# A graph layer on one core: windows over the sorted edges planned by a price per tile and slot

### Which function is being tuned?

```python
def edge_nn(x, W, b):
    h = relu(x @ W.T + b)
    return relu(h @ W.T + b)
S = layernorm(x)[src]
msgs = where(rel == r, edge_nn(S, W_rel[r], b_rel[r]), msgs)      # for both r
agg = segment_sum(msgs, dst, num_segments=3125)
i, f, g, o = split(agg @ W_ih.T + b_ih + b_hh)
hn = sigmoid(o) * tanh(sigmoid(i) * tanh(g))
x = x + W3(relu(W2(relu(W1(hn)))))
# then a feed-forward layer on the better half of the nodes, by a learned weight
x = x + ffn(layernorm(x))
```

### Which lines change?

One line of `windows()` changes, the cost by which the partition of the 393 counted tiles into groups is chosen:

```diff
@@ windows() @@
             for m in range(1, min(16, TH - t) + 1):
                 k = slots_for(t, m)
                 if k <= WIDE:
-                    ways.append((best[t + m][0] + k + 1.0, m, k))
+                    ways.append((best[t + m][0] + k * (0.084 + 0.0209 * m) + 0.3, m, k))
             best[t] = min(ways)
```

### What did one profiled run look like?

The page is one execution under the profiler, slowest core; times in us unless marked ns, Lnnn a source line. Parts: engine busy times, 40 slices in busy tenths (PEclk is TensorE's granted clock), DMA queues, the critical chain, the costliest instruction groups (busy, mean ns, idle before and its releaser), DMA issues.

```text
span 811.5 us, 9028 instructions
## 1 busy us (share of the span) xinstructions
PE 713.5 (88%) x2917; PEld 428.3 (53%) x2917; DVE 443.0 (55%) x1548; ACT 241.8 (30%) x406; POOL 430.7 (53%) x764
## 2 busy tenths in 40 slices
PE   2989995668799998998995799999999999889986
PEld 1666682124355554454662355656656466357655
DVE  6749679998878886661322502504226316115275
ACT  1343440111322333343121243232433233231601
POOL 5000004787777777776667767765427777763000
PEclk9999996999999999999998699999999999989999
DMA  9211113222233332333453333332213323331004
GB/s 265 80 53 51 55 66 97 72 81 79 76 92 91 92 102 76 92 94 89 128 195 97 92 92 103 89 93 70 61 32 92 104 84 100 96 91 53 1 0 159
DMA packets 39367, 71.67 MB, mean 88 GB/s; under 512 B 8447, under 2 KB 25872, under 8 KB 39312
## 3 DMA queue, kind: packets, MB, share of 16 engines
q0 software_dynamic: 19200, 52.45, 22.4%
q1 hardware_dynamic: 19296, 17.77, 6.8%
q10 hardware_dynamic: 816, 0.79, 0.4%
HBM read 61.23 MB, written 9.75 MB: 87 GB/s over the span
## 4 chain that ended last, share of the span: by engine, by line
PE 60%; DVE 15%; POOL 13%; issue 5%; DMA 4%; ACT 1%; SPq 0%; DVEq 0%; POOLq 0%
PE BIG L1150 19%; POOL ring L941 12%; PE SM L1233 10%; PE AG L1336 6%; PE BIG L1109 6%; PE SM L1317 6%; DVE oh_row L1651 5%; DMA ring<-message_table,rowT 3%; DVE oh_key L1641 3%; PE SM L1120 3%; PE AG L1120 3%; PE BIG L1187 2%; PE BIG L1304 2%; PE BIG L1090 2%; PE SM L1208 2%
## 5 line engine op out<-in xcount | busy, mean ns | idle before, releaser
L941 POOL DMA_INDIRECT ring<-message_table,rowT x400 | 409.0, 1023 | 269.6 <-DMA message_table<-late 118.0
L1336 PE MATMUL AG<-ring,onehot 128*128 128x512 f16 x400 | 105.0, 395 | 25.6 <-DMA ring<-message_table,rowT 25.1
L1233 PE MATMUL SM<-half_b,late 128*128 128x256 f32 x400 | 94.0, 382 | 0.9 <-ACT late L1060 0.6
L1233 PEld LDWEIGHTS SM<-half_b,late 128*128 128x128 f32 x400 | 74.4, 190 | 18.4 <-issue 5.7
L1651 DVE TENSOR_SCALAR oh_row<-iota,lists 128x128 f16<-128x128 f16 x393 | 78.1, 274 | 10.8 <-PE BIG L1304 10.7
L1336 PEld LDWEIGHTS AG<-ring,onehot 128*128 128x128 f16 x400 | 44.2, 116 | 73.1 <-DMA ring<-message_table,rowT 23.8
L1304 PE MATMUL BIG<-oh_key,oh_row 128*128 128x500 f16 (+5 forms) x225 | 65.3, 371 | 19.5 <-DVE oh_row L1651 18.3
L1150 PE MATMUL BIG<-fT,half_a 128*128 128x512 f32 (+1 forms) x192 | 81.6, 580 | 0.0
L1641 DVE TENSOR_SCALAR oh_key<-iota,lists 128x500 f16<-128x500 f16 (+5 forms) x225 | 67.5, 346 | 20.2 <-PE BIG L1304 19.8
L1150 PE MATMUL BIG<-half_b,half_a 128*128 128x512 f32 (+2 forms) x200 | 73.0, 521 | 0.5 <-ACT half_b L1030 0.5
L1014 ACT ACTIVATE half_a<-BIG 128x500 f16<-128x500 f32 (+5 forms) x69 | 37.0, 547 | 114.5 <-PE BIG L1304 112.6
(11 more groups left out here) (199 smaller groups left out, 828.7 us busy)
## 6 DMA issues: line engine op xcount, KB each, us to landing
ring<-message_table,rowT POOLq DMA_INDIRECT x400, 2.8
message_table<-late SPq DMA_DIRECT2D x10, 512.0 KB, 3.5
out<-X SPq DMA_DIRECT2D x24, 128.0 KB
X<-in_x SPq DMA_DIRECT2D x4, 512.0 KB, 6.1
half_a<-in_f SPq DMA_DIRECT2D x1, 1024.0 KB, 5.5
half_b<-in_f SPq DMA_DIRECT2D x1, 1024.0 KB, 10.1
message_table<-late SPq DMA_DIRECT2D x2, 384.0 KB, 2.9
half_a<-in_w_ih_t SPq DMA_DIRECT2D x1, 768.0 KB, 4.1
```

The lines of the kernel that those rows point to most:

```text
L941: nc.gpsimd.indirect_dma_start(ring[:, to * W:(to + 1) * W], None, table, bass.IndirectOffsetOnAxis(ap=rowT[:, t:t + 1], axis=0)).then_inc ...
L1233: last = nc.tensor.matmul(bank, hidden_of(s)[:, c, j * P:(j + 1) * P], F2[:, c, :], start=(c == 0), stop=(c == HC - 1))
L1336: mm = nc.tensor.matmul(AG[w % 2][:, :], hot[:, :, i], ring[:, to:to + W], start=(c == FIRST_OF[w] and i == lo), stop=(c == LAST_OF[w] and ...
```

### How fast was the old version?

| | us |
|---|---|
| median of 3 runs | 810.4 (809.53 to 812.89) |
| the profiled execution | 813.29 |
| its span, first to last instruction | 811.5 |
| PE busy | 713.5 |
| DVE busy | 443.0 |
| POOL busy | 430.7 |
| ACT busy | 241.8 |

### What was expected?

POOL's gather queue, delayed by DVE's masks, was taken as the bound. Gather savings of 3.8 us to 190 us and 1.0 us to 230 us make 4.8; 810.4 less 4.8 gives 805.6 us, range 802.4 to 807.9.

### What happened to the run time?

The kernel now needs 1.2% less time.

The changed kernel takes 800.31 us (median of 4 runs, 798.33 to 801.04) where the kernel before, run beside it, takes 810.3 us (809.53 to 812.89). The ratio is 0.9884, with a 95% interval of 0.9855 to 0.9913: 1.2% faster, 10.0 us. Forecast were 805.6 us, 4.8 us faster, with a band of 802.4 to 807.9 us around it; the measured time lies outside that band. 800.4 us was the figure of rival 2, "the gathers go almost free", to which the prediction gave a chance of 0.08.

A forecast was written before the change was run, and what follows sets the result against it.

The forecast's parts named there:

- rival 2: First-stage gathers pass almost free beside masks of 3 to 7 slots: 10 us gained, 800.4 us; chance 0.08.
- What bounds the kernel: POOL's gather queue, delayed by DVE's masks, sets the visit at 446.64 us; the remaining 364 us follow from it.
- DVE's saving: Narrower key masks save DVE 5.0 us in the first stage and 1.4 us after, 6.5 us in all.
- The evictions, the small operations and the memsets: Thirteen more evictions (2.2 us of ACT), 18 small DVE operations (1.4 us), nine memsets: all hidden behind waits, costing nothing.
- 0.80 x (13.2 − 8.5) = 3.8 us: First stage, to 190 us: modelled gather losses at old less new mask widths, scaled to the measured excess; 3.8 us saved.
- 1.0 us: Gathers from 190 to 230 us: a quarter of their excess of some 4.0 us is saved.
- the run of keys less 0.56 us: Loss of one gather per mask group: four key masks' time less 0.56 us; 0.48 at ten slots, 0.32 at seven.
- Rival 1: Nothing moves: PE's waits hide savings and POOL's gathers hardly shrink; 0 to 2.5 us gained, 808 to 810.4 us; chance 0.20.
- Rival 4: Slower: with shorter key runs, first-stage gathers miss their gap and take 2.2 us each; +10.3, 820.7 us; chance 0.08.
- the gather behind the second pause: Sign on POOL's line: this gather would start at about 182 instead of 186.05 us.
- near 441.8: Sign: the visit that waited until 446.64 us would start near 441.8 us, still waiting on a gather's landing.
- rivals 2 and 3: The second of the pair: PE's matmuls set the time throughout, so 10.6 us would go, 799.8 us; chance 0.04.

The follow-up runs named there:

- e1: The changed kernel with every key mask written 500 columns wide by DVE, PE reading only the new columns: 814.74 us.
- e2: The changed kernel with narrow key masks kept (first 16 wide), but PE multiplying 500 columns for every counted tile: 800.47 us.
- e5: The changed kernel with every key mask at least 350 columns wide on DVE: 801.86 us.
- e9: The kernel before, each key mask of 400 columns or more written as two instructions of 200 to 250: 811.6 us.
- e10: The changed kernel with all key masks 500 columns wide, each written as two instructions of 250: 817.16 us.
- e6: The changed kernel with every key mask at least 400 columns wide on DVE: 810.58 us.
- e3: The kernel before, widths unchanged, with key masks and row masks made in turn instead of in runs: 803.13 us.

### Why was the prediction right about the path, short by half, and wrong about what holds a gather?

- *What bounds the kernel* held. POOL's queue sets the visit at 446.64 us, the tail behind it moved as a block (365.2 us against 364.9), and PE's columns brought nothing by themselves (e1, e2). DVE's saved time was not tested alone; e5, in which DVE writes 242 slots more (some 3 us by the prediction's price), cannot be told from the changed kernel. That DVE has to keep up all the same is shown by e9 and e10.
- *DVE's saving* was right: 6.5 us forecast, 5.4 in the page, which is net of the 18 small operations more. The evictions, the small operations and the memsets cost nothing that can be seen.
- *The step that failed* is the term "0.80 x (13.2 − 8.5) = 3.8 us", with "1.0 us" for the stretch behind it. Measured, by gathers: the first 32 lost 10.2 us before and 2.2 after, 8.0 saved; the next 32 lost 6.0 and then 1.9, 4.1 saved. The loss was put down to the run of keys less 0.56 us, and two points, 1.42 us at ten slots and 1.32 at eight, were drawn on in a straight line to seven, six and four. e6 shows that the line holds down to eight and e5 that it ends there: between 400 and 350 columns the loss falls from 0.37 us to under 0.1. That two points agreed with a model did not make it valid beyond them. And the run was the wrong variable: in e3 runs of one mask still hold gathers, in e9 longer runs of narrower masks do not.
- *Rival 2* had it. The evidence that spoke for it was in the trace of the kernel before, five gathers beside masks of 250 columns (timeline of POOL):

```profile
130.62 1.11 POOL L941 DMA_INDIRECT ring<-message_table,rowT  x1 [117.99 <-DMA message_table<-late]
132.03 0.95 POOL L941 DMA_INDIRECT ring<-message_table,rowT  x1 [0.30 <-issue]
133.29 0.94 POOL L941 DMA_INDIRECT ring<-message_table,rowT  x1 [0.30 <-issue]
134.54 1.05 POOL L941 DMA_INDIRECT ring<-message_table,rowT  x1 [0.30 <-issue]
135.89 0.95 POOL L941 DMA_INDIRECT ring<-message_table,rowT  x1 [0.30 <-issue]
```

The prediction read them out of a window of eight, the last three of which lie beside masks of 400 columns (the sixth takes 1.63 us). It set them aside because the stretch was short and keys and rows did not yet come four and four. They were the only gathers of that trace at the widths to which most tiles of the first stage were to go, and so the nearest evidence.
- *What was luck*: 800.31 us lies 0.3 us inside the range of 8 in 10, 800.0 to 811.0, and only because that range was drawn down to rival 2. The sum of the forecast does not reach there.
- *Rival 1* is out: the mean gather of the first stage fell by 0.23 us. *Rival 4* is out as well, although what it described exists: gathers of 1.5 and 1.7 us still occur, but they are few.
- The signs named beforehand: the gather behind the second pause "at about 182" came at 175.44 us (8.6 us earlier from the first gather on, where 4 were forecast), gathers "about 1.15 us" took 1.02, the visit "near 441.8" came at 431.35 and on a landing, and the 364 us stayed (365.2 and 364.9 from the visit on).
- The port rule of the Trainium skill (SBUF — State Buffer, "Who interferes with whom") fits what happens when a gather gets in: one DVE mask is longer by about 0.2 us (0.45 against 0.26 us at 200 columns in e9), so the second does wait for the first there. It does not account for the held gathers, which lose 0.37 us beside masks of 400 columns and 0.47 beside 500, more than any one mask holds DVE, nor does it name a width; the measurement decides.

The profiled pair gives 13.3 us from the first gather on, the medians 10.0. The profiled execution of before lies 2.9 us above its median and that of after 2.0 below; how much of that is prologue and how much the order in which gathers met masks stays open.

What also stays open is why 400 columns hold a gather and 350 do not. e9 and e10 show that the columns of one instruction count, and not the sum or the run. They are not the only condition. Of the first 64 gathers of all thirteen traces, 832 in all, 385 met a key mask of 400 columns or more; 125 of these took over 1.2 us, up to 2.32, and 215 less than 1.05. Of the 403 that met only key masks of at most 350, six took over 1.2 us, the longest 1.30. A wide mask is thus what a long hold needs, but most gathers beside one pass. What decides between them, the moment of the start or something else, was not tested, and nothing here looks inside the engine.

### What carries over to other kernels?

Before a measured loss is scaled with a size, look for a row of the trace at the new size, however short, and give it more weight than a line through points on the other side. Where the queue of one engine sets the time, ask what delays each single instruction of it; the cure may lie in the width of another engine's instructions, and is worth its gain only up to the point where that engine becomes late itself (e9). And when two accounts of a change give the same time, as rivals 2 and 3 did, only a kernel with one half of the change tells them apart.

### What did the runs show of the hardware that was not expected?

- An indirect gather of POOL beside DVE's f16 tensor_scalar masks takes 0.94 to 1.04 us at 200 to 350 columns in the stretches shown (e5, e9); where it is held in step with DVE it takes 1.32 us at 400 (e6) and 1.42 at 500 (e1). Of 403 gathers beside masks of at most 350 columns the longest took 1.30 us; beside wider ones some took up to 2.32. The step between 350 and 400 columns is worth 8.7 us of this program (801.86 against 810.58).
- The same 500 columns in two instructions let the gathers through: loss 0.9 us in place of 20.8 for 64 gathers (e10 against e1).
- Breaking up the run does not suffice: with a row mask of 128 columns between any two keys of 500, gathers took 1.38 us in the first burst of e3.
- In the first stage the granted clock of TensorE was 0.88 before, 0.72 after (130 to 190 us), which is a mean between the two levels of 1.2 and 2.4 GHz, and 0.99 in e2. The kernel with 0.72 took 800.31 us; e2, with 0.99 and wider matmuls, took 800.47: where PE waits for masks, neither the clock nor the columns can be seen in the time.
